# Residual additions moved to VectorE, a convolution on 32x32 tiles, and keys stored twice, in a fused Mamba and window-attention kernel

## The chip, the cores and the metric

The kernel runs on one core of one Trainium2 chip. The metric is the device time of one execution in microseconds. A core has five instruction queues that run side by side and meet only at semaphores: TensorE (PE in the rows, its weight loads PEld), VectorE (DVE), ScalarE (ACT), GpSimd (POOL) and SyncE (SP), which here only issues DMAs. TensorE writes to PSUM, which has eight banks of 512 fp32 per partition; everything else lives in SBUF.

## What is computed

For 4096 tokens of 256 channels, two branches read the same layer norm and are added to the input:

```python
xn = layernorm(x)
out = x + mamba(xn) + attention_ffn(xn)

def mamba(xn):                       # 512 inner channels, 16 states
    xi, z = split(xn @ in_proj.T)
    xc = silu(causal_conv(xi, taps=4) + conv_b)     # one filter per channel
    dt, B, C = split(xc @ x_proj.T);  dt = softplus(dt @ dt_proj.T + dt_b)
    h[t] = exp(dt[t] * A) * h[t-1] + dt[t] * xc[t] * B[t]
    return ((h . C) + xc * D_param) * silu(z) @ out_proj.T

def attention_ffn(x):                # two layers, 8 heads of 64
    for l in (0, 1):
        q, k, v = split(shift_token(x) @ wqkv[l])
        q, k = rotary(l2norm(q) * q_scale), rotary(l2norm(k) * k_scale)
        x = x + attention(q, k, v) @ wo[l]          # own and previous window of 128, causal
        x = x + ffn(layernorm(shift_token(x)))      # (x @ w1a) * gelu(x @ w1g), then @ w2
    return x
```

shift_token takes the second half of the channels from the token before. rotary(q) is q * cos + rotate_half(q) * sin, where rotate_half swaps the two halves of 32 channels of each head.

## The kernel before

**Chunks and passes.** The tokens go in 8 chunks of T = 512. A chunk has four windows of 128 tokens and two layers, which makes eight attention blocks a = 0 to 7 (layer a // 4, window a % 4), and four feed-forward halves f = 0 to 3 (layer f // 2, two windows each). Its scan has 64 units (16 states by four groups of 128 channels). The stages of a chunk follow from each other: normalization, input projection, convolution, scan on one side; q, k, scores, softmax, output projection, feed-forward on the other, layer after layer.

**Order of the work.** Each engine has a list of words, written out by hand: PE_ORDER (line 73), DVE_ORDER (89), ACT_ORDER (103), POOL_ORDER (123), SP_ORDER (135), with a FIRST list (141 to 193) and a LAST list (199 to 263) for the two ends. passes_of (280) plays the first list once, the steady one six times and the last once. A word names a stage and its block; "+" ahead of it means the next chunk and "++" the one after that, so that a pass ends one chunk while it does most of the next. run_pass (571) calls the functions in that order. An engine works its list strictly in order: a word whose semaphore is not there yet stops all that is behind it. One word "scan" on VectorE (fill and step, lines 757 to 778) issues by turns two scan instructions (L761) or two products over 1024 elements (L754, L768).

**PSUM.** Seven banks form a ring. groups_of (476) hands them out in the order of TensorE's words, and notes in `emptied` which engine's signal says that a bank is read. A matmul waits with freed() (536) for the reader of its bank's last use, a reader waits with filled() (548) for the matmul. The eighth bank holds the attention output. An fp32 matmul appears in the trace as two records, one in bf16 and one transpose as one.

**The residual.** X holds the running sum of the attention branch, 256 channels of each of the four windows. The stage wo(a), attention_out (1457), first multiplies X by an identity into the bank (L1466, 256 columns) and then adds the eight records of the output projection (L1468). ScalarE copies the sum back to X (add_attention, L1101) and so signals x1_ready. w2(f), feed_out (1506), does the same for a half of 512 columns with two identity products (L1511) and twice twelve records of L1518; add_feed (L1110) copies and signals x2_ready. The shifted normalization of the feed-forward is sh(f) on TensorE (shift, 1472, L1480 and L1481), stats(f) on VectorE (shifted_stats, 860, L866 to L877), a root on GpSimd (rstd_of, L1257 to L1263), hn(f) on ScalarE (normalize, L967), then transposes (hT, L1305), the first matrix (hidden, L1499 and L1502), gelu, and h(f,i) on VectorE (L885). branch(h), add_mamba (L899), adds the Mamba branch to X at the end of a chunk.

**Attention.** turn(q,a) and turn(k,a), rotate (817), sum the squares (L823), multiply the two swapped halves by the sine (L833, L834, 256 columns each) and the whole by the cosine (L837). Stage s(a,c), scores (1394), first writes a mask (L1405, bf16) and then adds the products of 64x64 tiles (L1422). kT holds the keys of two windows, the newer one in slot w % 2 (heads_out on ScalarE, 1022: keys L1026, queries L1029); so in odd windows the keys that a query sees lie side by side, and in even ones they are two pieces, each with its own matmuls. m(a,p), row_max (L843), takes the maxima, o(a), VectorE's heads_out (L857), scales the attention output.

**Convolution.** convd holds diagonal 64x64 blocks of the filter taps. convolve (1327) does a half of the channels at a time, in two banks:

```python
for k in range(TAPS):
    for c in range(2):
        for r in range(2):
            rows = slice(r * DH, (r + 1) * DH)
            m = pe.matmul(bank(it, ("conv", j0 + r))[c * DH:(c + 1) * DH, :],
                          convd[rows, (j0 + c) * TAPS + k, :], xin[rows, j0 + c, k:k + T], ...)
```

Two such halves, conv(0) and conv(1), give 64 records (L1338). The channels of the input projection are permuted on the host (`crossed`), so that what comes out of the tiles lies in its place.

**Around the steady words.** These are the parts of VectorE's and TensorE's old steady lists that matter most: VectorE has `+scan +scan +gate(0)` as its last words and `+scan +scan +scan o(6) m(7,0)` as its first; TensorE ends on `+pT(6,3) +o(6,0) +v(7) +w2(2) +o(6,1) +o(6,2)` and begins with `heads(7) +q(0) o(6,3) s(7,0)`.

Of the kernel before, what the change touches and what calls it, by code (L numbers as in the profile page):

```python
# [25 lines left out]
TAPS = 4  # L26
RANK = 16
# [47 lines left out]
o(7,3) wo(7) sh(3) +v(0) +heads(0) +q(1) +s(0,0) hT(3) +s(0,1) h(3,0) +dt(1) h(3,1) +k(1) h(3,2) h(3,3)  # L75
h(3,4) h(3,5) out(0) w2(3) +pT(0,0) +pT(0,1) +pT(0,2) +pT(0,3) +o(0,0) +rb(0) +o(0,1) out(1) +heads(1) +q(2)
+z(0) +k(2) +z(1) +z(2) +s(1,0) +o(0,2) +s(1,1) +v(1) +o(0,3) +pT(1,0) +pT(1,1) +pT(1,2) +z(3) +pT(1,3)
+v(2) +o(1,0) +o(1,1) +rb(1) +o(1,2) +o(1,3) +wo(0) +heads(2) +q(3) +wo(1) +s(2,0) +s(2,1) +sh(0) +k(3)
+pT(2,0) +pT(2,1) +pT(2,2) +pT(2,3) +v(3) +o(2,0) +o(2,1) +hT(0) +o(2,2) +o(2,3) +h(0,0) +h(0,1) +h(0,2)
+h(0,3) +h(0,4) +h(0,5) +rb(2) ++xnT(0) +heads(3) +w2(0) +s(3,0) +s(3,1) ++xnT(1) +wo(2) +x2T(0) +pT(3,0)  # L80
++in(0) +pT(3,1) +pT(3,2) +o(3,0) +pT(3,3) +q(4) +k(4) +o(3,1) ++in(1) +rb(3) +o(3,2) +o(3,3) ++in(2) +wo(3)
++in(3) +sh(1) ++conv(0) ++conv(1) +heads(4) +q(5) +hT(1) +k(5) +h(1,0) +h(1,1) +h(1,2) +h(1,3) +h(1,4)
+h(1,5) ++xdbl +v(4) +s(4,0) +s(4,1) +w2(1) +pT(4,0) +pT(4,1) +heads(5) +x2T(1) ++dt(0) +pT(4,2) +pT(4,3)
+s(5,0) +q(6) +o(4,0) +o(4,1) +s(5,1) +k(6) +v(5) +o(4,2) +o(4,3) +rb(4) +pT(5,0) +pT(5,1) +pT(5,2) +pT(5,3)
+rb(5) +o(5,0) +o(5,1) +wo(4) +o(5,2) +o(5,3) +v(6) +wo(5) +sh(2) +heads(6) +q(7) +s(6,0) +k(7) +hT(2)
+s(6,1) +h(2,0) +h(2,1) +h(2,2) +pT(6,0) +h(2,3) +h(2,4) +h(2,5) +pT(6,1) +rb(6) +pT(6,2) +pT(6,3) +o(6,0)
+v(7) +w2(2) +o(6,1) +o(6,2)
# [3 lines left out]
stats(3) +scan +scan +m(0,0) +m(0,1) +turn(q,1) +m(0,2) +m(0,3) +scan gate(1) +scan h(3,0) h(3,1) +scan  # L91
+turn(k,1) h(3,2) +rinv(0) h(3,3) +scan h(3,4) h(3,5) +scan +scan branch(0) +scan +scan +scan branch(1)
+scan +scan +scan +turn(q,2) +turn(k,2) +m(1,0) +m(1,1) +m(1,2) +m(1,3) +scan +scan +rinv(1) +o(0) ++norm(0)
+u(1) ++norm(1) +scan +scan +o(1) +scan +turn(q,3) +m(2,0) +m(2,1) +m(2,2) +m(2,3) +stats(0) +scan
+turn(k,3) +scan +scan +scan +h(0,0) +h(0,1) +scan +rinv(2) +h(0,2) +h(0,3) +scan +h(0,4) +h(0,5) +scan
+scan +scan +o(2) +m(3,0) +m(3,1) +m(3,2) +m(3,3) +scan +scan +rinv(3) +scan +scan +turn(q,4) +turn(k,4)
+o(3) +scan +scan +stats(1) +scan +scan +scan +scan +turn(q,5) +turn(k,5) +scan +scan +h(1,0) +h(1,1)
+h(1,2) +h(1,3) +scan +h(1,4) +h(1,5) +scan +m(4,0) +m(4,1) +m(4,2) +m(4,3) +scan +scan +scan +scan +rinv(4)
+m(5,0) +m(5,1) +scan +turn(q,6) +m(5,2) +m(5,3) +turn(k,6) +scan +rinv(5) +o(4) ++u(0) +scan +scan +o(5)
+scan +scan +stats(2) +scan +m(6,0) +m(6,1) +turn(q,7) +turn(k,7) +m(6,2) +m(6,3) +scan +scan +scan +rinv(6)  # L100
+h(2,0) +h(2,1) +h(2,2) +h(2,3) +h(2,4) +h(2,5) +scan +scan +gate(0)
# [183 lines left out]
def build(nc, io):  # L285
# [190 lines left out]
    def groups_of(order):  # L476
# [7 lines left out]
        for later, stage, *n in stages_of(order):  # L484
# [48 lines left out]
    def bank(it, name):  # L533
        return ring[at[it, name] % BANKS]
# [1115 lines left out]
```

## Time and profile before

| What | Value |
|---|---|
| Runs shown | 2088.31, 2089.26, 2094.57 us; median 2089.26 us |
| Profiled execution | 2090.28 us |
| Its span in the trace | 2088.5 us |
| Mean granted clock of TensorE, share of full speed | 0.984 |
| TensorE busy | 1899.0 us, 91% of the span, 14080 records |
| VectorE busy | 1850.7 us, 89%, 2502 instructions |
| ScalarE busy | 1675.5 us, 80%, 4124 instructions |
| GpSimd busy | 1165.1 us, 56%, 1214 instructions |
| Moved by DMA | 425.52 MB, 204 GB/s on average |

The span runs from the first to the last record of the trace; the execution's time has 1.8 us more around it. Busy is the time covered by an engine's records. The shares are means over a short first pass, six steady ones and the last.

### The profile page before, as it was taken

How to read it: one execution, taken by the hardware profiler on the slowest of the kernel's cores; microseconds unless marked ns; L12 is line 12 of the kernel's file. 1: busy time of each engine (PE TensorE's matmuls, PEld its weight loads, DVE VectorE, ACT ScalarE, POOL GpSimd, SP SyncE). 2: the span in 40 equal slices, each digit the busy share in tenths (PEclk: the TensorE clock that was granted, in tenths of full speed). 3: DMA queues.
4: the chain of work that ended last, by engine and by line, in shares of the span. 5: the costliest groups of instructions: out<-in, count | busy, mean ns of one | idle time of the engine just before them, and what ended most of it. 6: DMA issues, size and time to landing. Idle time of an engine off the chain costs nothing. (4 is left out here: it accounts for less than half of the span.)

```text
span 2088.5 us, 44037 instructions
## 1 busy us (share of the span) xinstructions
PE 1899.0 (91%) x14080; PEld 1330.6 (64%) x14080; DVE 1850.7 (89%) x2502; ACT 1675.5 (80%) x4124; POOL 1165.1 (56%) x1214
## 2 busy tenths in 40 slices
PE   6678899999999999999999999999999999998897
PEld 2455666766666666666676666666666666666566
DVE  2988998999999999998999999999999999999791
ACT  4867887988878888888879888888888888887772
POOL 3545565566555665555666565465655566546440
PEclk9999999999999999999999999999999999999999
DMA  4698799788796797888988889978889779788762
GB/s 156 175 215 207 182 241 229 182 202 232 199 258 162 190 269 182 228 204 214 227 215 194 205 234 220 236 171 207 226 207 254 166 190 265 171 210 228 209 141 48
DMA packets 131860, 425.52 MB, mean 204 GB/s; under 512 B 13584, under 2 KB 34832, under 8 KB 113072
## 3 DMA queue, kind: packets, MB, share of 16 engines
q0 software_dynamic: 64512, 184.58, 47.5%
q1 hardware_dynamic: 67120, 238.12, 33.9%
q8 instruction: 117, 1.92, 0.3%
q14 instruction: 111, 0.91, 0.1%
HBM read 241.76 MB, written 155.71 MB: 190 GB/s over the span
## 5 line engine op out<-in xcount | busy, mean ns | idle before, releaser
L761 DVE TENSOR_TENSOR_SCAN hb<-dA,state,hb 128x512 f32<-128x512 f32 x512 | 639.7, 1290 | 3.7 <-ACT dA L937 3.7
L937 ACT ACTIVATE dA<-dt_sb,par 128x512 f32<-128x512 f32 x512 | 350.9, 729 | 57.7 <-DMA ysum<-dA 56.4
L1157 POOL COPY state<-hb 128x2 f32<-128x2 f32 x256 | 241.1, 942 | 276.1 <-DVE hb L761 275.9
L1173 POOL DMA_DIRECT2D ysum<-dA x256 | 223.1, 892 | 298.9 <-DVE dA L768 173.8
L754 DVE TENSOR_TENSOR hb<-u_sb,bc 128x1024 f32<-128x1024 f32 x256 | 316.3, 1235 | 5.3 <-POOL state L1157 4.1
L768 DVE TENSOR_TENSOR dA<-hb,bc 128x1024 f32<-128x1024 f32 x256 | 318.7, 1245 | 0.0
L1499 PE MATMUL ring<-hT,w 128*128 128x256 f32 x1280 | 293.4, 386 | 8.8 <-ACT hT L1085 4.3
L1039 ACT ACTIVATE rot<-rot,rnorm 128x64 f32<-128x64 f32 x1024 | 255.5, 338 | 57.0 <-POOL rnorm L1242 49.9
L1499 PEld LDWEIGHTS ring<-hT,w 128*128 128x128 f32 x1280 | 242.0, 192 | 56.8 <-ACT hT L1085 14.8
L1242 POOL TENSOR_TENSOR rnorm<-rnorm,powers 128x8 f32<-128x8 f32 x128 | 262.3, 2049 | 23.5 <-POOL rnorm L1239 22.0
L1064 ACT ACTIVATE probs<-ring,nmax 128x256 f32<-128x256 f32 x512 | 235.0, 483 | 26.1 <-DVE nmax L843 25.0
L1251 POOL DMA_DIRECT2D rot<-sq x128 | 118.7, 937 | 168.5 <-DVE sq L837 149.8
L1384 PE MATMUL ring<-wqkv,xnT 128*128 128x512 f32 x384 | 193.7, 632 | 1.2 <-issue 0.8
L1384 PE MATMUL ring<-wqkv,x2T 128*128 128x512 f32 x384 | 185.6, 613 | 3.6 <-ACT x2T L1116 2.5
L843 DVE TENSOR_REDUCE nmax<-ring 128x2 f32<-128x512 f32 x256 | 161.8, 682 | 23.0 <-PE ring L1422 22.8
L1072 ACT ACTIVATE pT<-ring 128x512 f32<-128x512 f32 x256 | 147.1, 614 | 43.7 <-PE ring L1305 23.8
L1305 PE MATMUL ring<-ident,probs 128*128 128x128 f32 x1024 | 146.0, 282 | 38.8 <-ACT probs L1064 36.0
L1518 PE MATMUL ring<-w,hid 128*128 128x256 f32 x768 | 176.5, 379 | 1.1 <-DVE hid L885 1.1
L1305 PEld LDWEIGHTS ring<-ident,probs 128*128 128x128 f32 x1024 | 115.9, 143 | 82.8 <-ACT probs L1064 53.1
L1518 PEld LDWEIGHTS ring<-w,hid 128*128 128x128 f32 x768 | 145.8, 190 | 21.2 <-DVE hid L885 1.5
L1443 PE MATMUL heads_out<-pT,V 128*64 128x128 f32 x2048 | 148.8, 280 | 4.6 <-ACT pT L1072 4.6
L1443 PEld LDWEIGHTS heads_out<-pT,V 128*64 128x64 f32 x2048 | 111.3, 137 | 62.4 <-issue 62.1
(122 smaller groups left out, 3533.3 us busy)
## 6 DMA issues: line engine op xcount, KB each, us to landing
bc<-bc_rows SPq DMA_DIRECT2D x128, 1024.0 KB, 6.1
ysum<-dA POOLq DMA_DIRECT2D x256, 512.0 KB, 8.2
rot<-sq POOLq DMA_DIRECT2D x128, 256.0 KB, 6.8
wqkv<-in_wqkv SPq DMA_DIRECT2D x48, 512.0 KB, 7.0
w<-in_w SPq DMA_DIRECT2D x16, 1408.0 KB, 11.3
w<-in_w SPq DMA_DIRECT2D x16, 896.0 KB, 9.7
tab<-in_tab SPq DMA_DIRECT2D x64, 128.0 KB, 6.5
wo<-in_wo SPq DMA_DIRECT2D x16, 512.0 KB, 9.7
```

The source lines that it names most:

```text
L754: dve.tensor_tensor(hb[:, slot:slot + 2, :], u_pair, bc[:, g % 2, :, 0, :], ALU.mult)\
L761: dve.tensor_tensor_scan(hb[:, k % H_RING, :], dA[:, k % DA_RING, :], hb[:, k % H_RING, :], state[:, k:k + 1], ALU.mult, ALU.add).then_inc ...
L768: dve.tensor_tensor(dA[:, out:out + 2, :], hb[:, slot:slot + 2, :], bc[:, g % 2, :, 1, :], ALU.mult).then_inc(hC_ready.sem, 1)
L937: act.activation(dA[:, k % DA_RING, :], dt_sb[:, j, :], ACT.Exp, scale=par[:, C_ALOG + n:C_ALOG + n + 1]).then_inc(dA_ready.sem, 1)
L1039: act.activation(rot[:, i, h * DH:(h + 1) * DH], rot[:, i, h * DH:(h + 1) * DH], ACT.Copy, scale=rnorm[:, i * HEADS + h:i * HEADS + h + 1] ...
L1157: pool.tensor_copy(state[:, 2 * m:2 * m + 2], hb[:, slot:slot + 2, T - 1]).then_inc(state_saved.sem, 1)
L1242: pool.tensor_tensor(rnorm[:, part], rnorm[:, part], powers[:, part], ALU.pow).then_inc(rnorm_ready.sem, 1)
L1305: m = pe.transpose(bank(it, name)[:, b * P:(b + 1) * P], block_, ident[:, :])
L1384: m = pe.matmul(bank(it, name)[:, :], (x2T if l else xnT)[:, ft, off:off + WIN], wqkv[:, ft, i * 512:(i + 1) * 512], start=(ft == 0), stop ...
L1443: m = pe.matmul(obank[odd * DH:(odd + 1) * DH, g * WIN:(g + 1) * WIN], V[:, a // NW, s, h * DH:(h + 1) * DH], pT[:, g % 2, 2 * odd + s, :] ...
L1499: m = pe.matmul(out[:, part * 256:(part + 1) * 256], w1[:, ft, col:col + P], hT[:, ft, :], **edge)
L1518: m = pe.matmul(bank(it, ("w2", f))[:, v * D:(v + 1) * D], hid[:, i, toks], w2[:, i + v if last else i, :], start=False, stop=(i == NH - 1))
```

## The change

Four things change; the numbers of chunks, blocks and words per engine otherwise stay.

1. *Residual additions by VectorE.* The identity products of attention_out and feed_out go, and so do TensorE's waits for X there. ScalarE's copies go, as words and as functions. VectorE gets the words wo(a) and w2(f): it adds the bank to X and gives x1_ready or x2_ready. add_feed keeps the waits that ScalarE's copy had and adds one for x1_ready.
2. *Convolution on 32x32 tiles.* All four groups of channels go in one word, conv, into four banks at once: 4 taps by 4 by 4 tiles, 128 records. convd gets four set-up operations on VectorE in place of two. Both host permutation and word lists follow.
3. *Keys of every other block stored twice.* kT gets a third slot per layer. An even window's keys go to slot 2 and are copied to slot 0, so that every window's keys lie side by side; the scores of even windows have the same 16 records as those of odd ones. The mask's column order follows.
4. *One sine product.* L833 and L834 become one operation of 512 elements, which reads the two halves of each head in reverse order.

Where the new words of VectorE stand in the steady list is in the diff. In the FIRST list wo(0) and wo(1) stand ahead of m(2,0) and m(2,1), w2(0) and wo(2) between scans behind m(3,3), wo(3) ahead of stats(1), w2(1) between scans behind m(4,3), wo(4) and wo(5) ahead of stats(2), and w2(2) behind gate(0) at the end. In the LAST list the end reads `+rinv(7) +w2(2) +o(6) +o(7) +wo(6) +gate(0) +wo(7) +stats(3) +gate(1)` and, after the last hidden words, `+w2(3) +branch(1)`. ScalarE's lists only lose the wo and w2 words, TensorE's only have conv in place of conv(0) conv(1); GpSimd's and SyncE's are the same words.

```diff
 DVE_ORDER = """
-+scan +scan +scan o(6) m(7,0) m(7,1) +turn(q,0) m(7,2) m(7,3) +turn(k,0) +scan rinv(7) +scan o(7) +scan
-stats(3) +scan +scan +m(0,0) ...
++scan +scan +scan o(6) m(7,0) m(7,1) +turn(q,0) m(7,2) m(7,3) +turn(k,0) +scan rinv(7) +scan o(7) +scan wo(6)
+wo(7) stats(3) +scan +scan +m(0,0) +m(0,1) +turn(q,1) +m(0,2) +m(0,3) +scan gate(1) +scan h(3,0) h(3,1) +scan
++turn(k,1) h(3,2) +rinv(0) h(3,3) +scan h(3,4) h(3,5) +scan +scan branch(0) +scan w2(3) +scan +scan branch(1)
 +scan +scan +scan +turn(q,2) +turn(k,2) +m(1,0) +m(1,1) +m(1,2) +m(1,3) +scan +scan +rinv(1) +o(0) ++norm(0)
++u(1) ++norm(1) +scan +scan +o(1) +scan +turn(q,3) +wo(0) +wo(1) +m(2,0) +m(2,1) +m(2,2) +m(2,3) +stats(0)
++scan +turn(k,3) +scan +scan +scan +h(0,0) +h(0,1) +scan +rinv(2) +h(0,2) +h(0,3) +scan +h(0,4) +h(0,5) +scan
++scan +scan +o(2) +w2(0) +m(3,0) +m(3,1) +m(3,2) +m(3,3) +scan +scan +rinv(3) +scan +wo(2) +scan +turn(q,4)
++turn(k,4) +o(3) +scan +scan +wo(3) +stats(1) +scan +scan +scan +scan +turn(q,5) +turn(k,5) +scan +scan
++h(1,0) +h(1,1) +h(1,2) +h(1,3) +scan +h(1,4) +h(1,5) +scan +m(4,0) +m(4,1) +m(4,2) +m(4,3) +scan +scan +w2(1)
++scan +scan +rinv(4) +m(5,0) +m(5,1) +scan +turn(q,6) +m(5,2) +m(5,3) +turn(k,6) +scan +rinv(5) +o(4) ++u(0)
++scan +scan +wo(4) +o(5) +scan +scan +wo(5) +stats(2) +scan +m(6,0) +m(6,1) +turn(q,7) +turn(k,7) +m(6,2)
++m(6,3) +scan +scan +scan +rinv(6) +h(2,0) +h(2,1) +h(2,2) +h(2,3) +h(2,4) +h(2,5) +scan +scan +gate(0) +w2(2)
 """
@@ rotate
-                dve.tensor_tensor(out[:, :, 0:DH // 2], src[:, :, DH // 2:DH], lo, ALU.mult)
-                dve.tensor_tensor(out[:, :, DH // 2:DH], src[:, :, 0:DH // 2], hi, ALU.mult)\
-                   .then_inc(sine_ready.sem, 1)
+                dve.tensor_tensor(out, halves[:, :, ::-1, :], sin, ALU.mult).then_inc(sine_ready.sem, 1)
@@ new on VectorE
+            def add_attention(a):
+                l, w = divmod(a, NW)
+                if l:
+                    dve.wait_ge(*x2_ready.at(it, w // 2 + 1))
+                else:
+                    dve.wait_ge(*x0_ready.at(it, w + 1))
+                dve.wait_ge(*filled(it, ("wo", a)))
+                dve.tensor_tensor(X[:, w, :], bank(it, ("wo", a))[:, 0:D], X[:, w, :], ALU.add).then_inc(x1_ready.sem, 1)
+
+            def add_feed(f):
+                half = f % 2
+                dve.wait_ge(*filled(it, ("w2", f)))
+                dve.wait_ge(*x1_ready.at(it, f // 2 * NW + half * 2 + 2))
+                dve.wait_ge(*last_saved.at(it, f + 1))
+                dve.wait_ge(*filled(it, ("sh", f)))
+                dve.wait_ge(*stats2_ready.at(it, 4 * f + 4))
+                dve.wait_ge(*hn_ready.at(it, 4 * f + 4))
+                dve.tensor_tensor(X[:, 2 * half:2 * half + 2, :], bank(it, ("w2", f))[:, :].rearrange("p (w d) -> p w d", w=2),
+                                  X[:, 2 * half:2 * half + 2, :], ALU.add).then_inc(x2_ready.sem, 1)
@@ heads_out on ScalarE
-                act.activation(kT[:, l, :, w % 2, :], bank(it, ("kT", a))[:, :].rearrange("p (a t) -> p a t", a=PAIRS),
+                act.activation(kT[:, l, :, 2 - w % 2, :], bank(it, ("kT", a))[:, :].rearrange("p (a t) -> p a t", a=PAIRS),
...
+                if w % 2 == 0:
+                    act.wait_ge(*kT_ready.at(it, a + 1))
+                    act.activation(kT[:, l, :, 0, :], kT[:, l, :, 2, :], ACT.Copy)
@@ convolve
+                for r in range(NJ):
+                    pe.wait_ge(*freed(it, ("conv", r)))
                 for k in range(TAPS):
+                    for j in range(NJ):
+                        for r in range(NJ):
+                            rows = slice(r * Q, (r + 1) * Q)
+                            m = pe.matmul(bank(it, ("conv", r))[j * Q:(j + 1) * Q, :], convd[rows, j * TAPS + k, :],
+                                          xin[rows, j, k:k + T], start=(k == 0), stop=(k == TAPS - 1),
@@ scores
-                elif w % 2 == 0:
-                    spans = [[(0, 64), (128, 256)], [(0, 128), (192, 256)]]
                 else:
-                    spans = [[(0, 192)], [(64, 256)]]
+                    spans = [(0, 192), (64, 256)]
@@ attention_out
-                pe.matmul(bank(it, ("wo", a))[:, 0:D], ident[:, :], X[:, w, :], start=True, stop=False)
                 for k in range(NJ):
@@ feed_out
-                pe.wait_ge(*x1_ready.at(it, f // 2 * NW + f % 2 * 2 + 2))
                 for v in range(2):
-                    pe.matmul(bank(it, ("w2", f))[:, v * D:(v + 1) * D], ident[:, :], X[:, f % 2 * 2 + v, :],
-                              start=True, stop=False)
```

## Rows read from the trace of the kernel before

**Rows 1.** Busy us (records) of PE, PEld, DVE, ACT, POOL; clock; DMA share; GB/s

```profile
1056.00:1308.00 252.00, 236.72 (x1818) 166.52 (x1818) 235.29 (x317) 212.73 (x527) 150.88 (x156) 1.00 0.86 217
```

**Rows 2.** Waits of VectorE (DVE), 1056 to 1308: us in total, times, longest

```profile
DVE nmax L843 <- PE ring L1422: 4.0, 6, 1.8
DVE stats L868 <- PE ring L1481: 3.0, 3, 1.7
...
DVE oT L857 <- PE heads_out L1443: 2.0, 2, 1.6
DVE X L899 <- PE ring L1537: 2.0, 1, 2.0
```

**Rows 3.** Timeline of TensorE (PE): start, us, line, [idle before <-releaser]

```profile
1269.02 0.63 PE L1305 MATMUL ring<-ident,probs 128*128 128x128 f32 x4 [0.21 <-DVE hid L885]
...
1274.04 0.59 PE L1511 MATMUL ring<-X,ident 128*128 128x256 f32 x2
1274.47 2.75 PE L1518 MATMUL ring<-w,hid 128*128 128x256 f32 x12
...
1277.49 2.75 PE L1518 MATMUL ring<-w,hid 128*128 128x256 f32 x12
```

**Rows 4.** Same view of TensorE: score products and the convolution

```profile
1252.95 0.84 PE L1422 MATMUL ring<-kT,qT 64*64 64x64 f32 x32
...
1284.77 0.82 PE L1422 MATMUL ring<-kT,qT 64*64 64x192 f32 x16
...
1433.96 7.10 PE L1338 MATMUL ring<-xin,convd 64*64 64x512 f32 x64
```

**Rows 5.** Timeline of VectorE, 1266 to 1303

```profile
1275.98 1.28 DVE L894 TENSOR_TENSOR sz<-xin,sz 128x512 f32<-128x512 f32 x2
...
1284.65 0.69 DVE L857 TENSOR_TENSOR oT<-heads_out,rb 128x512 f32<-128x512 f32 x1 [0.39 <-PE heads_out L1443]
1285.65 1.29 DVE L843 TENSOR_REDUCE nmax<-ring 128x2 f32<-128x512 f32 x2 [0.31 <-PE ring L1422]
...
1287.45 0.41 DVE L833 TENSOR_TENSOR rot<-ring,tabs 128x256 f32<-128x256 f32 x1
...
1288.11 0.68 DVE L837 TENSOR_TENSOR sq<-ring,tabs 128x512 f32<-128x512 f32 x1
1288.71 1.28 DVE L843 TENSOR_REDUCE nmax<-ring 128x2 f32<-128x512 f32 x2
...
1296.46 0.67 DVE L857 TENSOR_TENSOR oT<-heads_out,rb 128x512 f32<-128x512 f32 x1
...
1301.29 0.30 DVE L868 BATCH_NORM_STATS2 stats<-ring 128x6 f32<-128x128 f32 x1 [1.69 <-PE ring L1481]
```

**Rows 6.** Timelines of ScalarE, TensorE, VectorE and GpSimd around stats(2)

```profile
1248.62 0.36 ACT L1101 ACTIVATE X<-ring 128x256 f32<-128x256 f32 x1
...
1254.84 0.49 ACT L967 ACTIVATE hn<-X,shift,rstd 128x128 f32<-128x128 f32 x1 [1.36 <-POOL shift L1263]
...
1249.03 0.49 PE L1480 MATMUL ring<-X,down 128*128 128x128 f32 x2 [1.33 <-ACT X L1101]
...
1256.55 0.63 PE L1305 MATMUL ring<-ident,hn 128*128 128x128 f32 x4 [0.85 <-ACT hn L967]
...
1250.23 0.30 DVE L868 BATCH_NORM_STATS2 stats<-ring 128x6 f32<-128x128 f32 x1 [0.20 <-PE ring L1481]
...
1251.33 0.17 DVE L877 TENSOR_SCALAR mv<-mv 128x2 f32<-128x2 f32 x1
...
1252.50 0.26 POOL L1257 TENSOR_SCALAR rstd<-mv 128x2 f32<-128x2 f32 x1
```

**Rows 7.** Groups of instructions: busy us, mean ns | idle before

```profile
L1026 ACT ACTIVATE kT<-ring 128x512 f32<-128x512 f32 x64 | 38.2, 597 | 15.7 <-PE ring L1305 15.7
...
L1139 POOL MEMSET kT<- 128x2048 f32 x1 | 1.8, 1805 | 0.0
```

**Rows 8.** Chain of waits, its end: start, us, engine, line

```profile
2074.45 0.63 PE ring L1511 x2
```

More of the change, by code:

```diff
@@ new lines @@
++start(1) +z(2) +dA +dA +e(1,0) +e(1,1) +e(1,2) +e(1,3) +dA +pT(1,0) +pT(1,1) +dA +v(1) +z(3) +pT(1,2)
++pT(1,3) +turn(q,2) +turn(k,2) +rb(1) +v(2) +dA +q(3) +heads(2) +skip(1) +dA +dA +e(2,0) +e(2,1) +e(2,2)
++e(2,3) +k(3) ++xn(0) +pT(2,0) +pT(2,1) +hn(0) +pT(2,2) +pT(2,3) +hT(0) +v(3) +dA +dA +dA +h(0,0) +h(0,1)
++turn(q,3) +h(0,2) +h(0,3) +turn(k,3) +h(0,4) +h(0,5) +dA +rb(2) +dA +heads(3) ++xnT(0) +dA ++xn(1) +dA
++last(0) +dA +dA ++xnT(1) +e(3,0) +e(3,1) +e(3,2) +e(3,3) +pT(3,0) +x2T(0) +dA +pT(3,1) +pT(3,2) +q(4) +k(4)
@@ L165 @@
+h(1,3) h(1,4) scan scan h(1,5) m(4,0) m(4,1) m(4,2) m(4,3) scan scan scan w2(1) scan scan turn(q,6) turn(k,6)
+rinv(4) m(5,0) m(5,1) m(5,2) m(5,3) scan scan rinv(5) o(4) scan scan +u(0) o(5) scan scan wo(4) wo(5) stats(2)
+scan m(6,0) m(6,1) turn(q,7) m(6,2) m(6,3) scan scan turn(k,7) h(2,0) h(2,1) h(2,2) scan rinv(6) scan h(2,3)
+h(2,4) h(2,5) scan scan gate(0) w2(2)
 """
@@ new lines @@
++e(1,2) +e(1,3) +pT(1,0) +start(0) +turn(q,2) +turn(k,2) +rb(0) +z(0) +pT(1,1) +q(3) +k(3) +dA +heads(2)
++pT(1,2) +pT(1,3) +dA +dA +dA +rb(1) +z(1) +dA +dA +e(2,0) +e(2,1) +e(2,2) +e(2,3) +z(2) +z(3) +hn(0) +dA
++hT(0) +dA +dA +turn(q,3) +pT(2,0) +last(0) +dA +v(2) +pT(2,1) +dA +dA +h(0,0) +turn(k,3) +rb(2) +h(0,1)
++h(0,2) +h(0,3) +h(0,4) +h(0,5) +dA +heads(3) +dA +dA +dA +x2T(0) +start(1) +q(4) +e(3,0) +e(3,1) +k(4)
++pT(2,2) +pT(2,3) +e(3,2) +e(3,3) +dA +dA +v(3) +pT(3,0) +pT(3,1) +pT(3,2) +dA +dA +pT(3,3) +dA +rb(3)
@@ L250 @@
++h(2,2) +pT(6,1) +h(2,3) +turn(k,7) +pT(6,2) +heads(7) +h(2,4) +h(2,5) +dA +dA +e(7,0) +e(7,1) +pT(6,3) +dA
++last(2) +e(7,2) +v(7) +e(7,3) +rb(6) +pT(7,0) +pT(7,1) +rb(7) +pT(7,2) +pT(7,3) +hn(3) +hT(3) +h(3,0) +h(3,1)
++h(3,2) +h(3,3) +h(3,4) +h(3,5) +last(3)
 """
@@ L903, in stages @@
                     "turn": rotate, "m": row_max, "rinv": invert, "o": heads_out,
[L904 removed]
+                    "stats": shifted_stats, "h": hidden, "wo": add_attention, "w2": add_feed,
                     "gate": gate, "branch": add_mamba}
@@ L1397, in scores @@
                 pe.wait_ge(*kT_ready.at(it, a + 1))
-                first = 2 * WIN if it == 0 and w == 0 else w % 2 * WIN
+                first = 2 * WIN if it == 0 and w == 0 else 0
+                own = (w + 1) % 2 * WIN
                 for p in (2 * c, 2 * c + 1):
```

336 lines of the change are left out of this document (140 added, 196 removed).

## The prediction

> **What bounds the kernel now.** I read the table of busy time by stretches first, for 252 us in the middle, about one pass of the steady order [rows 1]. The reader is to see two engines that look full, TensorE with 236.72 us and VectorE with 235.29, and ScalarE some way behind with 212.73; the granted clock is 1.00, so nothing here is a matter of the clock. The two shares are not the same kind of number. TensorE's records overlap: in w2(2) fourteen records start from 1274.47 to 1277.49, 0.216 us apart, so twelve take 2.59 us, and yet their row gives 2.75 [rows 3], because the end of a record lies after the start of the next. So TensorE's busy time hides short stalls, and VectorE, whose instructions overlap by 0.08 us at most [rows 5], is the engine with least to spare. The Trainium skill says so too (Perfetto Trace Analysis, Identifying the Most-Contended Engine): matmul occupancy is no measure of headroom, for VectorE occupancy is, and the engine with most should be relieved first. By that rule a change that takes from TensorE and gives to VectorE goes the wrong way; what it would cost is the third rival.
>
> Then I read who VectorE waits for in the same stretch [rows 2]: TensorE before the row maxima (4.0 us), the statistics (3.0), the attention output (2.0) and the last addition (2.0). No engine is full; each pass is a chain that runs from engine to engine, so only work on that chain counts. I followed it through one pass, 1210 to 1460, by the timelines.
>
> **TensorE's part.** Each identity matmul is two records, 0.43 us for a pair (1274.04 to 1274.47, [rows 3]). A pass has eight in attention_out and eight in feed_out, so 16 x 0.43 = 6.9 us go. The convolution is 64 records in 7.10 us [rows 4]; four tiles at a time make 16 rounds of 0.43. Sixteen tiles at a time need 8 rounds, 3.5 us. The trace shows no 32x32 tile, so I bound it: 3.5 us if all sixteen run at once, 7.1 if four do, and 14.2 if 128 records go as slowly as 64 do now in twos. I take 3.5, since the 64x64 tiles already overlap completely. Storing keys twice halves the score records of even blocks, but 32 short records take 0.84 us and the 16 long ones of an odd block 0.82 [rows 4]: columns set the time, and I book nothing. Together TensorE loses 10.4 us of work a pass.
>
> **VectorE's and ScalarE's part.** A 512-element operation on PSUM takes 0.60 us from start to start (1288.11 to 1288.71), a 256-element one 0.33 (two from 1287.45 to 1288.11) [rows 5]. Eight additions of 256 and four of 512 are 8 x 0.33 + 4 x 0.60 = 5.0 us. The sine product as one operation of 512 replaces two of 256: 0.06 saved, 16 times, 1.0 us. VectorE gains 4.0 us a pass. A reversed half has no row; between 0.60 and 1.2 us I take 0.60, since its runs of 32 are those of the two old operations. The Trainium skill (VectorE: DVE Perf Modes, The DRAIN you can't avoid) has the next operation start only when the pipeline is empty; with whole durations the additions would be about 6.0 us. The trace disagrees: the next one starts before the recorded end.
>
> ScalarE loses eight copies like the 0.36 us one and four of 128x512, and gains four copies of the keys at 0.60 each [rows 6, 7]: about 2.9 us less. Those copies follow the two copies of heads() and need no wait for another engine.
>
> **Where the additions land.** VectorE works in order, so an addition stops everything behind it until its bank is full, and everything waits for x1 or x2 one queue further on.
>
> *w2(2)* stands at the very end of the steady order, behind gate(0). In the pass shown gate(0) runs from 1275.98 and ends at 1277.27 [rows 5]. TensorE ends w2(2) at 1280.24, or 1279.37 without its four identity records [rows 3]. VectorE would stand still for 2.1 us and then add for 0.6: 2.7 us. Before, ScalarE took that wait, and VectorE ran scans. Behind it are only 0.39 and 0.31 us of waits before o(6) and m(7,0) [rows 5], both on TensorE, which is now earlier; then nothing until o(7) at 1296.46. The turn of q saves 0.06 (that of k as much). So o(7) comes 2.7 - 0.7 - 0.1 = 1.9 us later, and what follows hangs on it: wo(7), the statistics, the GpSimd root, ScalarE's normalization. The same pattern stands in all six steady passes; in the sixth, whose next pass is the last with its other order, I let most of the delay be taken up. Can TensorE reach w2(2) earlier? It waited 0.21 us at 1269.02 for VectorE [rows 3], 5 us before, and 0.85 us at 1256.55 for ScalarE [rows 6], so time gained earlier is lost in those waits.
>
> *wo(5)* stands directly ahead of stats(2). Before, ScalarE copied at 1248.62, TensorE shifted from 1249.03, and VectorE met its result at 1250.23 with 0.20 us of wait [rows 6]. Now VectorE reaches the addition at about 1250.1 (0.33 for wo(4) included), adds, and TensorE's shift of about 1.15 us comes after that: the statistics end 1.4 us later. VectorE's part ended at 1251.50 and GpSimd only took it up at 1252.50, 1.0 us later; I let 0.7 of the 1.4 us be absorbed there, so 0.7 us is left on the path to hn(2), for which ScalarE waited 1.36 us [rows 6].
>
> *The others are covered.* wo(6) and wo(7), 0.66 us, lie in the 1.69 us that stats(3) waits at 1301.29 [rows 5]; x1 comes as late as with ScalarE's copy. wo(3) lies in the like wait of stats(1), w2(3) in the wait of the last addition (2.0 us, [rows 2]), and wo(0) and wo(1) replace copies that ScalarE made no earlier. Without these waits they would cost 0.3 to 0.6 us each. w2(0), w2(1) and wo(2) come where VectorE has over 1 us before it waits next.
>
> *Gains on the path* are small. wo(3) without its identity starts the shift of stats(1) 0.1 us earlier, two turns on the path give 0.1 each, ScalarE loses 0.65 us of copies and gains 0.48 in front of e(2,0). That is 0.4 us. The convolution lies where VectorE runs scans and waits for nothing from TensorE: 3.5 us less there is worth nothing, and up to 3.5 us more would still be hidden. Later waits for the projections end by a chain through GpSimd's root and ScalarE, which the change does not touch.
>
> Sum of a steady pass: 1.9 + 0.7 - 0.4 = +2.2 us, taken as +2.3 with the extra waits that add_feed places ahead of its addition. Five passes give 11.5, the sixth 1.6: +13.
>
> **The two ends.** In the last pass the path runs through TensorE, and wo(6), wo(7) and w2(3), whose identity pairs stand on the closing chain (one of the three stands in [rows 8]), give 0.43 + 0.43 + 0.87; other wo's about 1.2. I take -3 (bounds -6 and 0). At the start the convolution stands on the path, but its second half hid two silus; I take -2.5 of the 3.5. The memset of kT grows from 1.8 us [rows 7] by half, +0.9 on the path. In the rest of the first pass two identities count, -1. That is -2.6, bounds -5 and +1. Ends together: -5.6.
>
> Sum: +13 - 5.6 = +7.5 us. The profiled execution took 2090.28 us (span 2088.5 and 1.8 around it), 1.0 over the median of 2089.26; on the median this makes **2097 us**. Its own range, with 1.5 us a pass either way, is 2090 to 2106. A difference under 0.3%, 6.3 us, can't be told from none.
>
> **The rivals.** *TensorE was the bound* (faster). Its 94% busy and the 8.0 us that VectorE waits for it before maxima, attention output and last addition [rows 1, 2] speak for it. The point that decides: w2(2) full before gate(0) ends, 2.1 us earlier than I have it. Then the stall is gone, and if half of the 3 us of identities ahead of those waits comes off them, a pass makes 2.3 - 2.1 - 1.5 = -1.3 us; six of them and the ends, -13: 2076 us, between 2065 and 2083. Against it stand the waits at 1256.55 and 1269.02 [rows 3, 6]. Chance 0.22.
>
> *The delays are absorbed* (no change). VectorE's waits behind o(7), 1.69 us and more, would take up the 2.6 us if they were slack and not parts of the same chain; then the ends alone count: 2084. Chance 0.20.
>
> *VectorE is the bound* (slower). All of its 4.0 us counts in seven and a half passes: +30, 2119. Against it: 15 us of waits a pass are there to fill. Chance 0.09. This is the Trainium skill's rule above, taken at its word.
>
> *The convolution doesn't run sixteen wide* (the change doesn't do what it says). At 7.1 us all stays as forecast but the start; at 14.2 half of the extra 7 us would show in each pass, some +20. Chance 0.05, 2100 to 2120.
>
> **How the numbers follow.** The forecast has 0.44. Slower by over 0.3%: 0.32 of it and the last two rivals, 0.46. Within 0.3%: 0.12 of it and 0.17 of the absorbed case, 0.29. Faster: 0.22 and 0.03, 0.25. The range 2074 to 2110 leaves out half of the first rival and most of the third, about 0.2; the forecast's own stands above.
>
> **What would show it.** Right: VectorE idle for about 2 us before the addition of w2(2), ended by TensorE; stats(2) waiting about 0.9 us for the shift; a convolution of 3.5 us; scores of even blocks no shorter; o(7) to gate(0) of the next pass unchanged. Wrong: no idle time at w2(2), or a pass as short as before in spite of it; above all, waits before m, o and the last addition that shrink by more than VectorE's work grows.

## The result and the profile after

The changed kernel takes 2150.59 us (median of four runs, 2138.56 to 2151.98), the kernel before 2088.89 beside it: a ratio of 1.0271, 95% interval 1.0245 to 1.0297. The forecast was 2097, the range 2074 to 2110. The profiled execution took 2151.98 us with a span of 2150.2, 61.7 more than before; the table below is made on these spans.

TensorE is busy for 1881.2 us (before 1899.0), VectorE for 1880.5 (1850.7), ScalarE for 1654.8 (1675.5). So the work moved as forecast. What also changed is TensorE's mean granted clock, 0.956 against 0.984. With levels of 1 and one half, that is 2 x 0.044 x 2150 = 189 us at 1.2 GHz, against 2 x 0.016 x 2088 = 67. The first row is the six steady passes, from gate(0) to gate(0), the second the last pass to the end; columns as in [rows 1].

```profile
294.40:1822.30 1527.90, 1382.10 (x10029) 957.59 (x10028) 1405.91 (x1850) 1237.16 (x3051) 844.85 (x902) 0.97 0.84 208
1822.30:2150.20 327.90, 275.32 (x1796) 197.33 (x1794) 249.47 (x330) 214.36 (x530) 138.95 (x151) 0.91 0.66 161
```

Six passes take 1527.9 us, before 1490.1 (283.7 to 1773.8, at a clock of 0.99). Who TensorE waits for in one pass (us in total, times, longest): the second and third row stand behind VectorE's additions, where ScalarE's copies stood.

```profile
PE ring L1311 <- ACT probs L1084: 5.9, 5, 2.3
...
PE ring L1476 <- DVE X L900: 4.2, 3, 2.9
PE ring L1389 <- DVE X L900: 2.2, 1, 2.2
```

The three waits, in VectorE's and TensorE's timelines. First w2(2) on VectorE, behind gate(0); [rows 5] has the same gate(0) before:

```profile
1313.52 1.29 DVE L891 TENSOR_TENSOR sz<-xin,sz 128x512 f32<-128x512 f32 x2
1316.96 0.69 DVE L910 TENSOR_TENSOR X<-ring,X 128x512 f32<-128x512 f32 x1 [2.15 <-PE ring L1511]
1317.57 2.45 DVE L760 TENSOR_TENSOR_SCAN hb<-dA,state,hb 128x512 f32<-128x512 f32 x2
```

VectorE stands for 2.15 us. Then q(4) and sh(2) on TensorE, two stretches:

```profile
1199.88 0.66 PE L1311 MATMUL ring<-ident,probs 128*128 128x128 f32 x4
1202.75 5.37 PE L1389 MATMUL ring<-wqkv,x2T 128*128 128x512 f32 x8 [2.21 <-DVE X L900]
```

```profile
1280.75 1.97 PE L1464 MATMUL ring<-wo,oT 128*128 128x256 f32 x8 [0.57 <-issue]
1285.66 0.80 PE L1476 MATMUL ring<-X,down 128*128 128x128 f32 x2 [2.94 <-DVE X L900]
1286.25 0.63 PE L1477 MATMUL ring<-xl,down 128*128 128x128 f32 x2
...
1287.53 1.71 PE L1311 MATMUL ring<-ident,rot 128*128 128x128 f32 x8
1289.07 1.88 PE L1389 MATMUL ring<-wqkv,x2T 128*128 128x512 f32 x4
```

q(4) waits 2.21 us for an addition that it does not read: what holds it is the PSUM bank. Eight groups of banks are asked for between wo(2) and q(4), the first and the last counted, and there are seven; so q(4) gets wo(2)'s bank, and VectorE reads it out only behind four scan instructions, two products and a reciprocal. In VectorE's timeline wo(2) ends at 1202.60, 0.15 us before q(4) starts:

```profile
1202.20 0.40 DVE L900 TENSOR_TENSOR X<-ring,X 128x256 f32<-128x256 f32 x1
```

sh(2) waits 2.94 us, before 1.33 [rows 6]. And its records are slow: L1476 takes 0.80 us, where L1480 took 0.49 [rows 6], eight L1311 take 1.71. The clock of the two waits and of what follows each, in four stretches (columns as above; the clock is the third figure from the end):

```profile
1200.55:1202.75 2.20, 0.00 (x1) 0.04 (x1) 2.20 (x4) 0.10 (x1) 0.19 (x1) 1.00 0.00 0
1203.55:1206.90 3.35, 3.35 (x5) 1.35 (x4) 1.78 (x3) 0.60 (x1) 1.30 (x3) 0.50 0.70 215
1282.72:1285.50 2.78, 0.00 (x0) 0.00 (x0) 2.78 (x4) 1.24 (x5) 2.31 (x3) 0.99 0.85 164
1285.50:1288.90 3.40, 3.24 (x15) 3.24 (x16) 1.33 (x8) 0.28 (x1) 1.20 (x2) 0.50 1.05 210
```

In the waits TensorE does nothing at a clock of 1.00 and 0.99; behind each it works at 0.50. In the six steady passes of this trace such a stretch follows the wait of 2.94 us six times and that of 2.21 us five times, but a wait of 2.82 us before heads(2) only three times. So a wait can be paid twice, by its length and by the half speed of what it held up, and its length alone does not tell whether it is.

Prices, in groups of instructions (busy us, mean ns | idle before):

```profile
L1424 PE MATMUL ring<-kT,qT 64*64 64x192 f32 x1984 | 104.9, 329 | 0.0
...
L832 DVE TENSOR_TENSOR rot<-ring,tabs 128x512 f32<-128x512 f32 x128 | 87.1, 680 | 0.0
...
L1343 PE MATMUL ring<-xin,convd 32*32 32x512 f32 x1024 | 35.7, 598 | 0.7 <-ACT xin L1002 0.7
...
L900 DVE TENSOR_TENSOR X<-ring,X 128x256 f32<-128x256 f32 x64 | 25.2, 412 | 0.6 <-PE ring L1464 0.6
...
L910 DVE TENSOR_TENSOR X<-ring,X 128x512 f32<-128x512 f32 x32 | 21.7, 678 | 17.5 <-PE ring L1511 17.4
...
L1050 ACT ACTIVATE kT<-kT 128x512 f32<-128x512 f32 x32 | 20.6, 644 | 0.0
```

The sine product takes 0.68 us, the same as any 512-element operation; additions take 0.41 and 0.68 us. The scores of even blocks are now 64x192 like the others. The convolution takes 35.7 / 8 = 4.46 us a chunk, not 3.5. But for the convolution, these prices are those of the prediction; the loss is not in them.

### The profile page after: what moved, and what is told of

It reads as the page before. It is cut to its first block and busy times, and to the rows that moved or that the text cites. A ratio compares the mean times of both kernels' runs of the same rounds, so it can differ in the third digit from the quotient of the medians.

```text
span 2150.2 us, 42559 instructions
## 1 busy us (share of the span) xinstructions
PE 1881.2 (87%) x13376; PEld 1300.2 (60%) x13376; DVE 1880.5 (87%) x2472; ACT 1654.8 (77%) x4060; POOL 1135.1 (53%) x1214
## 5 line engine op out<-in xcount | busy, mean ns | idle before, releaser
L1163 POOL COPY state<-hb 128x2 f32<-128x2 f32 x256 | 218.4, 853 | 323.1 <-DVE hb L760 323.0
L1248 POOL TENSOR_TENSOR rnorm<-rnorm,powers 128x8 f32<-128x8 f32 x128 | 249.1, 1946 | 23.5 <-POOL rnorm L1245 22.2
L1389 PE MATMUL ring<-wqkv,x2T 128*128 128x512 f32 x384 | 199.0, 651 | 21.9 <-DVE X L900 13.3
L1311 PE MATMUL ring<-ident,probs 128*128 128x128 f32 x1024 | 152.5, 290 | 58.7 <-ACT probs L1084 54.4
L1311 PEld LDWEIGHTS ring<-ident,probs 128*128 128x128 f32 x1024 | 120.0, 147 | 106.7 <-ACT probs L1084 77.1
L822 DVE TENSOR_REDUCE ssum<-sq 128x8 f32<-128x512 f32 x128 | 87.2, 681 | 81.8 <-ACT sq L1037 81.5
## 6 DMA issues: line engine op xcount, KB each, us to landing
w<-in_w SPq DMA_DIRECT2D x16, 1408.0 KB, 11.6
```

What stands on the lines that cost most here:

```text
L1248: pool.tensor_tensor(rnorm[:, part], rnorm[:, part], powers[:, part], ALU.pow).then_inc(rnorm_ready.sem, 1)
L1311: m = pe.transpose(bank(it, name)[:, b * P:(b + 1) * P], block_, ident[:, :])
L1389: m = pe.matmul(bank(it, name)[:, :], (x2T if l else xnT)[:, ft, off:off + WIN], wqkv[:, ft, i * 512:(i + 1) * 512], start=(ft == 0), stop ...
```

## The experiments

The table cuts a steady pass at words of VectorE's list and gives, for each piece, the mean of six passes less that of the kernel before, in us, from one profiled execution each. The first column holds w2(2), rinv(3) to o(3) the wait of q(4), stats(2) to m(6,0) that of sh(2). "Low" is the time at 1.2 GHz in the whole span, worked out as above.

| Kernel | gate(0) to o(7) | to m(2,0) | to rinv(3) | to o(3) | to stats(2) | to m(6,0) | to gate(0) | pass | low |
|---|---|---|---|---|---|---|---|---|---|
| before, its length | 20.4 | 82.2 | 37.6 | 10.2 | 71.5 | 4.5 | 22.1 | 248.3 | 67 |
| the change | 1.7 | -0.6 | 0.1 | 2.3 | 1.2 | 2.2 | -0.6 | 6.3 | 189 |
| e1_wo2 | 1.9 | -0.8 | 0.5 | -1.9 | 2.6 | 2.8 | -0.9 | 4.2 | 179 |
| e10_ring | 1.9 | -0.5 | 0.1 | -0.8 | 1.5 | 1.5 | -0.3 | 3.4 | 162 |
| e2_w22 | -0.1 | 0.0 | 0.1 | 2.5 | 1.7 | 1.7 | -0.5 | 5.5 | 184 |
| e3_wo5 | 2.2 | -0.9 | 0.2 | 2.3 | 1.1 | -0.7 | 0.6 | 4.6 | 184 |
| e5_fill | 1.5 | -0.4 | 0.2 | 2.6 | 0.5 | 0.5 | 0.1 | 5.0 | 111 |
| e4_all | -0.3 | -0.8 | 0.4 | -1.9 | 2.3 | -0.7 | 0.5 | -0.3 | 113 |
| e7_additions_undone | -0.1 | -0.6 | 0.3 | -1.0 | 0.7 | 0.0 | -0.1 | -0.9 | 96 |
| e12_additions_alone | 0.0 | 0.0 | 0.7 | -1.3 | 1.6 | -0.7 | 0.4 | 0.6 | 122 |

The kernel before, measured beside each group of runs, took 2088.9 to 2091.1 us. The whole times also hold luck in the first pass: up to turn(q,5) there, the change, e1, e3, e5 and e10 run the same words, and yet that word starts at 207.4 us in the profile of the change and at 200.4 to 203.9 in those of the other four (199.9 in the kernel before). So 3.5 to 7.0 us of what separates these profiles is no work of the edits. The table's pieces are of steady passes alone.

**e1_wo2.** One word moved:

```diff
-... +m(3,3) +scan +scan +rinv(3) +scan +wo(2) +scan ...
+... +m(3,3) +wo(2) +scan +scan +rinv(3) +scan +scan ...
```

> The changed kernel with one word moved: VectorE adds wo(2) right behind m(3,3) instead of four scan instructions pairs later. Theory (bank and clock): TensorE's q(4) waits 2.2 us a pass because its PSUM bank is the one that wo(2) still occupies, and the wait sets off one stretch of half clock. The wait goes in all six steady passes, 6 x 2.2 = 13 us, and with the half-clock stretches behind it up to 10 us more: 2128 to 2138 us against 2150.6. Rival (the passes are long for another reason, and the time is given back at the next wait): within 4 us of 2150.6.

Measured 2133.42 us, 17 less than the change (ratio to before 1.0203, 1.0163 to 1.0243). rinv(3) to o(3) goes from +2.3 to -1.9; 1.4 of the 4.2 us comes back before stats(2). Over both pieces +3.5 becomes +0.7.

**e10_ring.** e1 moves the addition, so it can't tell the bank from the sum itself. Here VectorE's list stays, and TensorE swaps two words, so that q(4) gets another bank:

```diff
-... +wo(2) +x2T(0) +pT(3,0) ...
+... +x2T(0) +wo(2) +pT(3,0) ...
```

> The changed kernel with two neighbouring words of TensorE swapped, x2T(0) ahead of wo(2), so that q(4) takes the bank of x2T(0), which ScalarE has long read, and k(4), 1.7 us later, that of wo(2); VectorE's list stays as it is. Theory (the bank makes q(4) wait): the wait of 2.2 us at q(4) goes and 0.3 to 0.8 us of it comes back at k(4); turn(q,4) comes 2 us earlier behind rinv(3); 2132 to 2143 us. Rival (q(4) waits for what VectorE adds, not for the bank, or the lateness of x1 counts): the wait and the 2150 us stay.

2129.26 us (1.0182, 1.0147 to 1.0218), 2.7 under the expected range. TensorE's timeline shows q(4) without a wait, and k(4), which has the bank now, with 0.49:

```profile
1188.40 1.88 PE L1389 MATMUL ring<-wqkv,x2T 128*128 128x512 f32 x4
1190.77 1.96 PE L1389 MATMUL ring<-wqkv,x2T 128*128 128x512 f32 x4 [0.49 <-DVE X L900]
```

From rinv(3) to stats(2) it is +0.7 again, as in e1, though VectorE adds wo(2) where the change does. The bank made q(4) wait.

**e2_w22.** w2(2) one scan word later, in the next pass:

```diff
-... +scan +scan +gate(0) +w2(2)
+... +scan +scan +gate(0)
-+scan +scan +scan o(6) m(7,0) ...
++scan w2(2) +scan +scan o(6) m(7,0) ...
```

> The changed kernel with one word moved: VectorE adds w2(2) one scan word later, behind the first scan of the next pass, when TensorE has long filled the bank. Theory: VectorE's stall of 2.15 us and TensorE's wait of 2.3 us ahead of pT(7,0) both go; o(7) comes 1.8 us earlier after gate(0); six passes and the first make 11 to 13 us, with a half-clock stretch about 14 us behind gate(0) gone in the passes that have one up to 5 us more: 2133 to 2140 us. Rival (the stall is slack that a later wait takes up): within 4 us of 2150.6.

2140.77 us (1.0234, 1.0196 to 1.0272), 10 less than the change and 0.8 over the expected range. VectorE's timeline shows the addition without idle time:

```profile
1309.47 1.28 DVE L892 TENSOR_TENSOR sz<-xin,sz 128x512 f32<-128x512 f32 x2
1310.67 2.45 DVE L761 TENSOR_TENSOR_SCAN hb<-dA,state,hb 128x512 f32<-128x512 f32 x2
1313.04 0.66 DVE L911 TENSOR_TENSOR X<-ring,X 128x512 f32<-128x512 f32 x1
```

The 1.7 us are gone from the first column. That is the stall as I priced it. The pass of 5.5 in the table holds one outlier, the first of the six with 261.8 us; the other five take 252.2 on average, 2.4 less than a pass of the change.

**e3_wo5.** wo(5) one scan word earlier:

```diff
-... +o(5) +scan +scan +wo(5) +stats(2) ...
+... +o(5) +scan +wo(5) +scan +stats(2) ...
```

> The changed kernel with one word moved: VectorE adds wo(5) one scan word earlier. Theory: TensorE's wait of 2.94 us before sh(2) falls to under 1, stats(2) no longer waits 2 us, the pass is some 2.2 us shorter, and of the two half-clock stretches near stats(2) at least one goes: 2128 to 2138 us. Rival (my prediction's price for this wait, 0.7 us a pass): 2145 us.

2135.44 us (1.0217, 1.0194 to 1.024), 15 less. On TensorE the wait of sh(2) is 0.67 us and its records are fast again:

```profile
1269.51 1.97 PE L1465 MATMUL ring<-wo,oT 128*128 128x256 f32 x8 [0.57 <-issue]
1272.15 0.49 PE L1477 MATMUL ring<-X,down 128*128 128x128 f32 x2 [0.67 <-DVE X L901]
...
1273.14 1.04 PE L1312 MATMUL ring<-ident,rot 128*128 128x128 f32 x8
```

The piece to m(6,0) is 2.9 us shorter, the pass only 1.7, and the low time hardly falls, from 189 to 184 us. TensorE now waits 1.98 us before hT(2), and in three of the six passes half speed follows there: part of the low time has moved.

**e5_fill.** The changed kernel, with products that nobody reads ahead of five of TensorE's waits, in a bank that it already holds; the real products overwrite them:

```diff
+            def warm(name, n):
+                if it == 0 and name[0] in ("kT", "pT") and name[1] < 4:
+                    return
+                pe.wait_ge(*freed(it, name))
+                for _ in range(n):
+                    pe.matmul(bank(it, name)[:, 0:256], ident[:, :], inw[:, 0, 0:256], start=True, stop=True)
@@ shift, ahead of the wait for x1
+                if f == 2:
+                    warm(("sh", 2), 5)
@@ heads, ahead of the wait for the norms
+                if a in (1, 2):
+                    warm(("kT", a), 5 if a == 2 else 3)
@@ flip_probs, ahead of the wait for the probabilities
+                if a in (4, 7) and g == 0:
+                    warm(("pT", a, 0), 4 if a == 4 else 4)
```

> The changed kernel with its word lists as they are, and with matrix products whose results nobody reads put on TensorE ahead of five of its long waits in each pass (before sh(2) 2.15 us of them, heads(2) 2.15, heads(1) 1.3, pT(7,0) and pT(4,0) 1.7 each). They lie in the time in which TensorE waits anyway. Theory (the waits cost twice, once by their length and once by the half-clock stretch behind them): the low stretches fall from 43 to under 28 and the time by 15 to 30 us, to 2120 to 2135 us. Rival (the clock is of no account, only the waits are): 2150 us or a little more, as TensorE has more to do.

2128.12 us (1.0174, 1.0149 to 1.0198), 22 less. TensorE has more to do and the kernel is faster. Not all of it is the fillers' doing: the two profiles differ by 17.9 us, and 6.2 of these stand before turn(q,5) of the first pass, at 201.2 us, while the first filler runs at 222.2. Some 12 us are left. Ten filler records, then sh(2) behind the addition that it waited for before:

```profile
1271.35 2.32 PE L1313 MATMUL ring<-inw,ident 128*128 128x256 f32 x10
1274.46 0.49 PE L1489 MATMUL ring<-X,down 128*128 128x128 f32 x2 [0.78 <-DVE X L900]
...
1275.45 1.04 PE L1318 MATMUL ring<-ident,rot 128*128 128x128 f32 x8
```

VectorE is where it was, wo(5) still holds up sh(2), and stats(2) to m(6,0) costs 0.5 us a pass instead of 2.2: the wait itself is the 0.5, the half clock behind it 1.7. VectorE's wait for the shift, first in the change and then here, shows 0.9 of it:

```profile
1287.77 0.30 DVE L865 BATCH_NORM_STATS2 stats<-ring 128x6 f32<-128x128 f32 x1 [1.97 <-PE ring L1477]
```

```profile
1275.66 0.30 DVE L865 BATCH_NORM_STATS2 stats<-ring 128x6 f32<-128x128 f32 x1 [1.05 <-PE ring L1490]
```

In the steady passes no stretch at half speed is left behind the five waits that have fillers. q(4) has none: it waits 2.21 us as before, and half speed follows in all six passes. But the low time fell by 78 us and the time by only 22, so half of the low time is not a fair price for it everywhere: at half speed TensorE also does work that nobody waits for.

**e4_all.** The three moves together.

> All three moves together. Theory (waits and the half-clock stretches that they set off): the three waits go, some 6.2 us a pass or 37 us, and with them most of the extra half-clock stretches (43 down to 25 or less): 2090 to 2112 us. Rival (the clock falls for another reason, such as the 32x32 tiles or fewer TensorE records): 2113 us with as many half-clock stretches as now.

2099.95 us (1.0049, 1.003 to 1.0068). The three moves take 50.6 us off, and a steady pass is as long as before. Alone they took 42 off together, a difference that the luck of the first pass can make. Of the 43 half-clock stretches 28 are left, more than the 25 expected. **e6_fill_all** adds fillers to it.

```diff
@@ heads
+                warm(("kT", a), 13 if (it, a) == (0, 4) else {1: 4, 2: 4}.get(a, 0) if it else 0)
@@ flip_probs
+                warm(("pT", a, g), 3 if it and (a, g) == (4, 0) else 0)
@@ shift
+                warm(("sh", f), 8 if (it, f) == (7, 2) else 0)
@@ flip_hn
+                warm(("hT", f), 10 if (it, f) == (7, 3) else 3 if it and f == 2 and it < 7 else 0)
```

> The kernel with the three words moved, and products nobody reads in TensorE's remaining waits: heads(1), heads(2), pT(4,0), hT(2), before heads(4) of the first pass, and before sh(2) and hT(3) of the last chunk. Theory (clock): low stretches fall from 28 to 15 or fewer and the time from 2100 to 2080 to 2092 us, at or under the kernel before. Rival (clock of no account): 2100 us or more.

2102.4 us (1.0054, 1.0036 to 1.0071): the low time falls from 113 to 88 us (19 stretches, 15 expected), the time does not, and the expected 2080 to 2092 us are missed. In the six steady passes it falls from 38 to 20 us, which is what the kernel before has, and a pass is as long as in e4_all: what low time went there was worth nothing. **e8_fill_first** has a filler in the first pass alone.

```diff
@@ heads
+                warm(("kT", a), 13 if (it, a) == (0, 4) else 0)
```

> The kernel with the three words moved, and 5.6 us of products nobody reads on TensorE in the first pass alone, between the convolution and heads(4), where TensorE waits 6.9 us. Theory (the shorter convolution leaves TensorE idle and the clock falls for the 10 us after it): the low stretch at 194 us goes, turn(q,5) of the first pass comes 3 to 5 us earlier and the whole is shorter by as much. Rival (idle time after the convolution costs nothing): no change of that time, within 1 us.

2106.41 us (1.0076, 1.0047 to 1.0104). The expectation failed: stats(1) to turn(q,5) is 1.8 us shorter than in e4_all, but the first pass as a whole is not (292.2 us against 289.1).

**e7_additions_undone.** The change without the additions: identities, copies and the lists of VectorE and ScalarE as before, the other three parts kept.

```diff
@@ attention_out (and the like in feed_out)
+                pe.matmul(bank(it, ("wo", a))[:, 0:D], ident[:, :], X[:, w, :], start=True, stop=False)
@@ add_attention, on ScalarE again (and add_feed)
+                act.activation(X[:, a % NW, :], bank(it, ("wo", a))[:, 0:D], ACT.Copy).then_inc(x1_ready.sem, 1)
```

> The changed kernel with only the residual additions undone: identity products on TensorE, copies on ScalarE, word lists of VectorE and ScalarE as before; the convolution on 32x32 tiles, the keys stored twice and the one sine product stay. Theory: the additions' places carry the loss, so most of the 60 us go: 2080 to 2100 us, with the first pass some 3 to 5 us longer for the half-clock stretch behind the shorter convolution and the steady passes about 1 us shorter each for the sine product. Rival (the other three parts carry the loss by themselves, through fewer TensorE records and a lower clock): over 2120 us.

2095.24 us, 1.0014 (0.9994 to 1.0033): no difference. The first pass is not longer, as I had expected, but the last is (below). **e11_conv_alone** has the convolution alone, on the kernel before.

```diff
-                    for c in range(2):
-                        for r in range(2):
+                    for j in range(NJ):
+                        for r in range(NJ):
```

> The kernel before with the convolution on 32x32 tiles over four banks alone. Its price by the trace is 4.5 us a chunk in place of 7.1. Theory (TensorE's time there is not on the path of a steady pass): steady passes unchanged within 0.5 us each, the first pass 0 to 2.5 us shorter, 2085 to 2092 us. Rival (shorter work leaves TensorE idle longer and the clock falls more often): 2094 to 2105 us.

2086.55 us, 0.9993 (0.998 to 1.0006): no difference either; in its profile, the fastest of twelve runs, a pass is 1.1 us shorter. **e12_additions_alone** has the additions alone, on the kernel before, at the places of e4_all.

```diff
@@ attention_out (and the like in feed_out)
-                pe.matmul(bank(it, ("wo", a))[:, 0:D], ident[:, :], X[:, w, :], start=True, stop=False)
@@ add_attention, on VectorE (and add_feed)
+                dve.tensor_tensor(X[:, w, :], bank(it, ("wo", a))[:, 0:D], X[:, w, :], ALU.add).then_inc(x1_ready.sem, 1)
```

> The kernel before with the residual additions on VectorE alone, at the places with the three words moved; convolution, keys and sine products as before. Theory (in good places the additions cost and give about nothing, and what is left of the loss stands in the two end passes): 2095 to 2103 us. Rival (the additions pay once their waits are gone): under 2088 us.

2104.11 us, 1.0061 (1.0041 to 1.008), 1.1 over the expected range. With e7 this says that the additions carry the loss, and that in good places they still pay nothing: a steady pass is 0.6 us longer than before.

**e9_ends.** e4_all with the additions of the two end lists moved by a word or two as well:

```diff
-... +o(5) +scan +turn(q,7) +wo(4) +turn(k,7) +wo(5) +stats(2) ...
+... +o(5) +scan +wo(4) +wo(5) +turn(q,7) +turn(k,7) +stats(2) ...
-... o(7) +scan +u(1) wo(6) wo(7) stats(3) ...
+... o(7) +scan wo(6) wo(7) +u(1) stats(3) ...
```

> The kernel with the three words moved, and the additions moved in the two end lists as well: in the last one wo(1), w2(0), w2(1), wo(5), wo(6) and wo(7) one or two words earlier, in the first one wo(4), wo(5) and w2(1). Theory (what is left of the loss stands in the ends, where TensorE waits 4.2, 3.6, 3.3, 1.8 and 1.6 us for VectorE's additions): the last pass gets 5 to 9 us shorter, 2100 to 2090 to 2095 us. Rival (the ends are bound elsewhere): 2098 to 2102 us.

2100.28 us (1.0044, 1.0023 to 1.0065). My theory fell: TensorE's waits before sh(2) and x2T(1) of the last pass shrink from 4.17 and 3.25 us to 0.92 and 0.98, and the last pass is no shorter (322.9 us against 319.9).

**What stays open.** Between the kernel before and e4_all are 9 us, in the two ends. The first pass, to gate(0), took 283.7, 282.5 and 277.7 us in the three kernels that add as before (the kernel before, e7, e11) and 285.5 to 294.4 in the eleven others; the last pass 314.7, 326.0 and 316.9 against 319.6 to 329.9. One place in the first pass was seen and not tried: ScalarE's turn(k,4) waits for the transfer that GpSimd starts for it, 3.66 us in e9_ends, none in the kernel before.

```profile
191.84 2.02 ACT L1060 ACTIVATE rot<-rot,rnorm 128x64 f32<-128x64 f32 x8 [1.03 <-DMA rot<-sq]
197.51 2.02 ACT L1060 ACTIVATE rot<-rot,rnorm 128x64 f32<-128x64 f32 x8 [3.66 <-DMA rot<-sq]
```

The profiles fall into two groups there. In nine of the eleven kernels with the new additions this transfer lands 9.0 to 10.8 us after GpSimd's instruction, ScalarE waits 2.9 to 6.4 us before turn(q,4) or turn(k,4), and from stats(1) to turn(q,5) are 16.6 to 19.4 us. In the kernel before, e7, e11, and also in e1 and e5, which have the new additions, it lands after 5.2 to 7.4 us, ScalarE waits 0.7 us at most, and the piece takes 11.6 to 14.0. In e4_all this piece is 5.1 us longer than before, almost all that its first pass loses (5.4). What makes the transfer late is open.

## Why the prediction was wrong

A steady pass was to be 2.2 us longer and is 6.3; six such are 37.8 of the 61.7 us. Step by step:

*w2(2)* was right: 1.9 us forecast, 1.7 in the table, the idle time 2.15 us where I had 2.1, and e2_w22 takes it away. But I wanted o(7) to gate(0) unchanged, and it is 4.6 us longer.

*wo(5)* was forecast at 0.7 us and measured at 2.2. The delay itself was sized well: with the fillers it costs 0.5, and stats(2) then waits 1.05 us for the shift, where I had 0.9 (1.97 in the change). What I left out is that TensorE, kept waiting for 2.94 us, comes back at half the clock.

*wo(2)* was the step that failed outright. I wrote that it comes "where VectorE has over 1 us before it waits next" and booked nothing. That looks at the engine that adds. An addition also gives a bank back, and the ring hands that bank out again seven groups later: 2.3 us a pass from rinv(3) to o(3), half speed behind the wait included, shown by e1_wo2 and e10_ring; taken up to stats(2) each of them removes 2.8.

*The clock* was the error beneath. I read 1.00 in one stretch [rows 1] and closed the matter, and I counted TensorE's removed records as a gain or as nothing, never as a wait.

The rest between the cuts: 1.2 us from o(3) to stats(2), not forecast, and three pieces of together -1.1 where I had gains of -0.4. In the former piece, right behind w2(1), which lost its identity products, TensorE waits 2.04 or 2.05 us before pT(4,0) for ScalarE's probabilities. The kernel before has 0.37 to 0.71 there; with the additions undone (e7) it is 0.84 to 1.18, with the additions alone (e12) 1.22 to 1.56. Half speed follows it in all six passes. That this wait is the 1.2 us is not shown: no run takes it away alone. The sum 1.7 + 2.2 + 2.3 + 1.2 - 1.1 is the 6.3.

*The ends* were forecast at -5.6 us. In the profiled execution the first pass is 10.7 us longer and the last 13.2, at a mean clock of 0.91 in both (before 0.95 and 0.97). Why the gains there did not come is not settled.

*The rivals.* TensorE as the bound and absorbed delays are out, as the time rose by 61.7 us. VectorE as the bound would have given 2119; it is out too, since e4_all has the same work on VectorE and takes 50.6 us less. The convolution runs in 4.46 us; e11_conv_alone shows that its length is off the path, as I had it. The sine product and the doubled keys have no run of their own; with the convolution they make no difference (e7).

*Two slips.* By its own 1.5 us a pass the forecast's range is 2088 to 2106, not 2090. And the operations that start before the recorded end of the one ahead do not contradict the Trainium skill (VectorE: DVE Perf Modes, The DRAIN you can't avoid). Its paragraph goes on that a next operation which is not held starts earlier, and the rows fit that (0.60 us from start to start, 0.68 recorded).

## What to carry to other kernels

When a read-out moves to another engine, ask first who gets the bank next and when, not only who waits for the sum. Price a wait of a TensorE that is nearly full by its length, and look in the clock of the stretch that follows for half speed, which can cost more than the wait itself (1.7 us beside 0.5 at sh(2)). Work taken from TensorE is no gain where it fills a wait: here fillers that nobody reads took 22 us off, some 12 by their own doing, and nothing where the long waits were gone already (e6).

## What the runs showed of the hardware

Behind waits of 2.94 us TensorE came back at a clock of 0.50 in six of six passes, behind waits of 2.21 us in five of six, behind waits of 2.82 us at another place in three, and records of 0.49 us then took 0.80. The Trainium skill (TensorE: Matmul & The Clock Gate, HAM oscillation — how this bites in real kernels) has a kernel whose TensorE waits for transfers in every step and starts each next step at the low clock; the trace agrees, with VectorE in the transfer's place, though not at every wait. 128 records on 32x32 tiles took 4.46 us, 1.6 times as fast as 64 on 64x64 tiles in 7.10 [rows 4], not twice.
